# Moving a weight split from VectorE and ScalarE to GpSimd, and cutting two tiles into column halves

## The chip, the cores and the metric

The kernel runs on the 8 NeuronCores of one Trainium2 chip (two dies, cores 0 to 3 and 4 to 7), one sequence of 2048 tokens per core, with no traffic between cores. The metric is the device time of one execution, in microseconds (us), given by its slowest core. Engines: PE (TensorE, matmuls), ACT (ScalarE), DVE (VectorE), POOL (GpSimd), SP (SyncE, which issues nearly all DMAs).

## The reference

A "macaron" block on `x` of shape (8, 2048, 512), in float32:

```
def ffn(x):                                   # a soft decision tree of depth 8
    q = x @ Wq.T ; gate = sigmoid(q @ routers.T)          # 255 gates a token
    leaf_prob = product of gate or 1 - gate along each of 256 root-to-leaf paths
    return (leaf_prob @ leaf_values) @ Wout.T + Wout_b
def attn(x):                                  # a gated linear recurrence over time
    r = sigmoid(x @ Wa + ba) ; i = sigmoid(x @ Wx + bx)
    at = sigmoid(Lam) * exp(-r * log 8) ; bt = sqrt(1 - at * at) * (i * x)
    return y with y[t] = at[t] * y[t-1] + bt[t]
x = x + 0.5 * ffn(layernorm(x))
x = x + attn(layernorm(x))
x = x + 0.5 * ffn(layernorm(x))
```

## The kernel before

**Tiling.** A core's 2048 tokens are 16 tiles of 128 tokens, taken in five groups of 2, 4, 4, 4 and 2 tiles (`SIZES`, L27). Every group goes through three stages: ffn 1 (names with 1), the recurrence (2), ffn 3 (3). In the first ffn and the third the same two folded weights are used: w1 = routers times Wq, w2 = leaf values times Wout. In the recurrence the weights are `wa` and `wx`, each 512 x 512; chunk c of a gate is 128 of its output channels.

**Two parts of a number.** All big products run in fp16 on PE, with each operand split into a high part (`...h`) and a low part (`...l`, the rest that the high part leaves out): high times high, high times low and low times high are summed in PSUM. Weights are first multiplied by a power of two from their peak (`w_scale`). For the gate weights `gate_weights_hi(c)` on ACT (L657) writes `wah` and `wxh`, each scaled on the way, and `gate_weights_lo(c)` on DVE (L1198, working line L1137) writes `wal` and `wxl` as weight times scale minus high part. `wa_s` and `wx_s`, the raw weights, lie in the buffers `decay` and `state`, which the recurrence takes later.

**Order of work.** Nothing is planned at run time: every engine has a list written out by hand, and semaphores tie the lists together. PE's is `ORDER` (L71). Around the change it goes: `w2` (1, 0) to (1, 3), the second half of w2, in fp32; `leaves1` and `ffn1` of group 0; `peaks`, `rows1` and `scales` mixed; `logits1` (1, 0) and (1, 1); `rows2` (0, 0) to (0, 3), which transposes the normalised rows of group 0; `pair` 0, the first chunk of both gates, r and i, in 24 matmuls of 256 columns; `r` (0, 1) and `i` (0, 1), 12 matmuls each; `leaves1` (1, 0) and (1, 1), which transpose the leaf probabilities of group 1; `ffn1` (1, 0) to (1, 3).

**Who feeds `pair` 0.** ACT normalises the two tiles (`norm_row(2, 0, t)`, L609), then for each of four column chunks k of the transposed rows writes the high part and a float32 copy (`rows_hi`, L620 to L628), then does the tanh of the gates of group 1 (`tanh_1(1, 0)` and (1, 1), L591). POOL subtracts the low parts (`columns_lo(2, 0, k)`, L428). POOL's list there is: `row_scales(1, 2)`, `row_shift(2, 0)`, four `normalise_row(1, 2, t)` (L419), four `columns_lo(2, 0, k)`, four `columns_lo(1, 2, k)`. DVE's list there is: `rows1_lo`, two row statistics, three transposes of squares, `gate_weights_lo(0)` and (1), a transpose, a row statistic, `tree_1(1)` (the tree of group 1, L976 to L1005, which waits for the two tanhs), and later `gate_weights_lo(2)` and (3).

**w2.** The product of leaf half j lies in bank 2 + j (`w2_products`, L1493). ACT makes the high part (`w2_hi(j)`, L674), DVE the low part (`w2_lo(j)`, L1195), and the first ffn tile waits for both halves (L1638).

**The end.** The last tile, `ffn3` (4, 1), is six matmuls of 512 columns into one bank, then one DVE instruction (`finish`, L1070), then one store of 256 KB from SP (`store(15, 1)`).

## Time and profile before

| | |
|---|---|
| median of 2 runs | 256.11 us (255.51 to 256.71) |
| profiled execution, its own time | 255.9 us |
| span of its slowest core (core 3) | 253.8 us, the others 251.3 to 253.7 us |
| PE busy | 242.0 us, 95% of the span |
| DVE, ACT, POOL busy | 189.6, 175.9, 95.2 us |
| share of the chain that ended last | PE 78%, ACT 8%, DMA 4%, DVE 3%, POOL 2% |

The span runs from the first to the last instruction of a core; the execution's own time has some 2 us around it. The clock column of a view is the share of full speed that was granted to PE. A wait is put down to the instruction that ended it.

### The profile page before, as it was taken

How to read it: one execution, taken by the hardware profiler on the slowest of the kernel's cores; microseconds unless marked ns; L12 is line 12 of the kernel's file. 1: busy time of each engine (PE TensorE's matmuls, PEld its weight loads, DVE VectorE, ACT ScalarE, POOL GpSimd, SP SyncE). 2: the span in 40 equal slices, each digit the busy share in tenths (PEclk: the TensorE clock that was granted, in tenths of full speed). 3: DMA queues.
4: the chain of work that ended last, by engine and by line, in shares of the span. 5: the costliest groups of instructions: out<-in, count | busy, mean ns of one | idle time of the engine just before them, and what ended most of it. 6: DMA issues, size and time to landing. Idle time of an engine off the chain costs nothing.

```text
span 253.8 us, 3985 instructions; the slowest of 8 cores (251.3 to 253.8 us)
## 1 busy us (share of the span) xinstructions
PE 242.0 (95%) x1348; PEld 149.6 (59%) x1348; DVE 189.6 (75%) x472; ACT 175.9 (69%) x303; POOL 95.2 (38%) x131
## 2 busy tenths in 40 slices
PE   5899879999999999999999999999999999999984
PEld 5785447765873446654445844446665888677641
DVE  4559778889879914676893978783958968992993
ACT  5206999974559689567779648768878889878120
POOL 1250097507526770205638012466304045083100
PEclk9999999888888888888888888888888889999999
DMA  6999910190062600513030071600030720022126
GB/s 134 251 300 337 310 77 4 18 226 8 0 142 42 151 0 0 116 52 84 0 83 3 0 167 14 154 0 0 2 84 0 165 86 0 1 85 83 59 109 248
DMA packets 11829, 22.80 MB, mean 90 GB/s; under 512 B 1185, under 2 KB 2977, under 8 KB 11554
## 3 DMA queue, kind: packets, MB, share of 16 engines
q1 hardware_dynamic: 11664, 22.55, 32.6%
q8 instruction: 11, 0.18, 0.3%
q14 instruction: 8, 0.07, 0.1%
q10 hardware_dynamic: 146, 0.01, 0.0%
HBM read 9.44 MB, written 4.19 MB: 54 GB/s over the span
## 4 chain that ended last, share of the span: by engine, by line
PE 78%; ACT 8%; DMA 4%; DVE 3%; issue 2%; POOL 2%; SPq 1%; ACTq 0%; POOLq 0%
PE psum L1518 44%; PE psum L1524 22%; DMA norm<-in_w_q 4%; PE psum L1500 3%; PE psum L1469 2%; PE psum L1620 2%; PE psum L1574 2%; POOL n3l L428 1%; DVE prob L999 1%; ACT squares L531 1%; ACT n3h L617 1%; ACT wah L655 1%; ACT wxh L655 1%; ACT leaf1h L545 1%; PE psum L1612 1%
## 5 line engine op out<-in xcount | busy, mean ns | idle before, releaser
L428 POOL TENSOR_TENSOR n2l<-cols,n2h 128x512 f16<-128x512 f32 (+1 forms) x20 | 19.0, 980 | 35.9 <-ACT n2h L617 33.8
L609 ACT ACTIVATE norm<-resid,shift,rstd 128x512 f32<-128x512 f32 x32 | 27.9, 933 | 3.5 <-POOL shift L401 3.5
L954 DVE BATCH_NORM_STATS2 stats<-resid 128x6 f32<-128x512 f32 x42 | 27.0, 679 | 4.1 <-DMA resid<-in_x 3.9
L1518 PE MATMUL psum<-n2h,wxh 128*128 128x512 f16 (+1 forms) x80 | 29.5, 381 | 0.0
L1518 PE MATMUL psum<-n2h,wxl 128*128 128x512 f16 (+1 forms) x80 | 29.5, 381 | 0.0
L1518 PE MATMUL psum<-n2h,wal 128*128 128x512 f16 (+1 forms) x80 | 29.4, 384 | 0.0
L1518 PE MATMUL psum<-n2h,wah 128*128 128x512 f16 (+1 forms) x80 | 29.4, 384 | 0.0
L391 POOL TENSOR_SCALAR var_eps<-moments 128x4 f32<-128x4 f32 (+1 forms) x15 | 4.4, 291 | 64.4 <-DVE moments L959 62.8
L972 DVE TENSOR_TENSOR resid<-psum,resid 128x512 f32<-128x512 f32 x16 | 10.3, 682 | 18.7 <-PE psum L1620 18.7
L1524 PE MATMUL psum<-n2l,wah 128*128 128x512 f16 (+1 forms) x80 | 22.1, 384 | 0.2 <-POOL n2l L428 0.2
L1524 PE MATMUL psum<-n2l,wxh 128*128 128x512 f16 (+1 forms) x80 | 22.1, 381 | 0.0
L591 ACT ACTIVATE gate<-psum,scales 128x512 f32<-128x512 f32 x16 | 10.9, 692 | 15.0 <-PE psum L1524 11.2
L581 ACT ACTIVATE tanh_i<-psum,columns_s,scales 128x512 f32<-128x512 f32 (+1 forms) x20 | 13.6, 690 | 9.6 <-PE psum L1524 9.5
L551 ACT ACTIVATE tanh_r<-psum,columns_s,scales 128x512 f32<-128x512 f32 (+1 forms) x20 | 13.5, 691 | 8.7 <-PE psum L1524 8.6
L428 POOL TENSOR_TENSOR n1l<-norm,n1h 128x512 f16<-128x512 f32 (+1 forms) x12 | 13.3, 1136 | 13.4 <-ACT n1h L617 13.4
L1059 DVE TENSOR_TENSOR_SCAN state<-decay,carry,state 128x512 f32<-128x512 f32 (+1 forms) x16 | 17.9, 1161 | 0.0
L999 DVE SCALAR_TENSOR_TENSOR prob<-gate,prob 128x8 f32<-128x8 f32 (+5 forms) x100 | 16.0, 202 | 1.7
L1070 DVE SCALAR_TENSOR_TENSOR resid<-psum,scales,resid 128x512 f32<-128x512 f32 x16 | 11.6, 746 | 7.4 <-PE psum L1524 7.4
L1518 PE MATMUL psum<-w2h,leaf1h 128*128 128x512 f16 x36 | 15.2, 423 | 1.3 <-DVE w2l L1195 0.6
L1518 PE MATMUL psum<-w1h,n3h 128*128 128x256 f16 x64 | 15.8, 285 | 0.2 <-ACT tanh_i L581 0.2
L1518 PE MATMUL psum<-w1l,n3h 128*128 128x256 f16 x64 | 15.8, 285 | 0.0
L428 POOL TENSOR_TENSOR n3l<-norm,n3h 128x512 f16<-128x512 f32 (+1 forms) x12 | 11.6, 995 | 10.8 <-ACT n3h L617 10.8
(160 smaller groups left out, 608.3 us busy)
## 6 DMA issues: line engine op xcount, KB each, us to landing
norm<-squares SPq DMA_DIRECT2D x16, 256.0 KB, 4.4
out_x<-resid SPq DMA_DIRECT2D x7, 512.0 KB, 3.0
resid<-in_x SPq DMA_DIRECT2D x3, 1024.0 KB, 17.6
cols<-squares_b SPq DMA_DIRECT2D x12, 256.0 KB, 4.5
norm<-in_w_q SPq DMA_DIRECT2D x4, 256.0 KB, 9.5
resid<-in_x SPq DMA_DIRECT2D x2, 512.0 KB, 6.1
norm<-in_w_out SPq DMA_DIRECT2D x2, 512.0 KB, 11.1
state<-in_w_x SPq DMA_DIRECT2D x1, 1024.0 KB, 19.4
```

The source lines that it names most:

```text
L428: nc.gpsimd.tensor_tensor(split_view(nl[n][:, k, :], g), by_token(columns_of(n, g), g, k), split_view(nh[n][:, k, :], g), ALU.subtract).th ...
L551: nc.scalar.activation(tanh_r[c % 2][:, tokens(g)], psum[:, gate_bank(g, c, 0), tokens(g)], ACT.Tanh, bias=ba_half[:, c:c + 1], scale=act_ ...
L581: nc.scalar.activation(tanh_i[c % 2][:, tokens(g)].rearrange("p (q t j) -> p t q j", q=QUADS, t=SIZES[g]), split_view(psum[:, gate_bank(g, ...
L591: nc.scalar.activation(gates[:, 2 * j:2 * j + 2, :].rearrange("p t n -> p (t n)"), psum[:, banks[j], :], ACT.Tanh, scale=act_scale[:, W_1: ...
L609: nc.scalar.activation(to, of, ACT.Identity, bias=shift[n][:, at:at + 1], scale=rstd[n][:, at:at + 1]).then_inc(normed[n], 1)
L954: nc.vector.bn_stats(stats[n][:, at, :], resid[:, at, :]).then_inc(stat[n], 1)
L972: nc.vector.tensor_tensor(row, psum[:, BANKS["y", g][t], :].rearrange("p (k j r) -> p k r j", k=KD, r=QUADS), row, ALU.add).then_inc(added ...
L999: nc.vector.scalar_tensor_tensor(under[:, :, :, side], t, sign_of, probs[:, 0:size, n:2 * n], ALU.add, ALU.mult)\
L1059: nc.vector.tensor_tensor_scan(state[:, c, tokens(g)], decay[:, c, tokens(g)], state[:, c, tokens(g)], carry[:, c:c + 1] if g else 0.0, AL ...
L1070: nc.vector.scalar_tensor_tensor(resid[:, at, :], psum[:, BANKS["ffn3", g][t], :], ffn_scale, resid[:, at, :], ALU.mult, ALU.add).then_inc ...
L1518: nc.tensor.matmul(o, *pairs_[q], start=(q == 0), stop=False)
L1524: last = nc.tensor.matmul(o, *pairs_[q], start=False, stop=stop)
```

## The change

The split of `wx` is done in three steps on three engines: POOL multiplies `wx_s` by its scale in place, in four chunks; ACT copies each to fp16 as the high part, after `norm_row(2, 0, 1)` and before `rows_hi(2, 0, 0)`; POOL subtracts. DVE no longer touches `wx`. The first low part is made ahead of `columns_lo(2, 0, 0)`, the three others right behind `columns_lo(2, 0, 3)`. The second half of w2 is computed in two column halves, the second one in bank 7, and each is split on its own. The last tile is computed, added and stored in two column halves.

```diff
+    LAST_BANKS = (BANKS["ffn3", LAST][-1], BANKS["leaves3", LAST][0])
+    W2_SPLITS = [(0, 2, slice(0, D)), (1, 3, slice(0, D // 2)), (1, 7, slice(D // 2, D))]
@@ SP
+            def store_half(h):
+                at, col = ALL_TILES - 1, slice(h * D // 2, (h + 1) * D // 2)
+                sp.wait_ge(added3, ALL_TILES + h)
+                sp.dma_start(out_t[:, at, col], resid[:, at, col]).then_inc(stored, 16)
-            store(15, 1)
+            store_half(0)
+            store_half(1)
@@ POOL
+            def scale_wx(c):
+                ch = slice(c * P, c * P + P)
+                pool.wait_ge(scale_known, GATES_READY)
+                nc.gpsimd.tensor_scalar(wx_s[:, :, ch], wx_s[:, :, ch], w_scale[:, W_X:W_X + 1], 0.0,
+                                        ALU.mult, ALU.add).then_inc(wx_scaled, 1)
+            def wx_weights_lo(c):
+                ch = slice(c * P, c * P + P)
+                pool.wait_ge(wx_hi, c + 1)
+                nc.gpsimd.tensor_tensor(wxl[:, :, ch], wx_s[:, :, ch], wxh[:, :, ch], ALU.subtract).then_inc(wx_lo, 1)
             for t in range(4):
                 normalise_row(1, 2, t)
             for t in range(4):
+                scale_wx(t)
+            wx_weights_lo(0)
+            for t in range(4):
                 columns_lo(2, 0, t)
+            for t in range(1, 4):
+                wx_weights_lo(t)
             for t in range(4):
                 columns_lo(1, 2, t)
@@ ACT
-                weights_hi(GATES_READY, [(wah[:, :, ch], wa_s[:, :, ch], W_A), (wxh[:, :, ch], wx_s[:, :, ch], W_X)])
+                weights_hi(GATES_READY, [(wah[:, :, ch], wa_s[:, :, ch], W_A)])
+            def wx_weights_hi(c):
+                ch = slice(c * P, c * P + P)
+                act.wait_ge(wx_scaled, c + 1)
+                nc.scalar.activation(wxh[:, :, ch], wx_s[:, :, ch], ACT.Copy).then_inc(wx_hi, 1)
             w2_hi(0)
             mean_row(2, 3)
             w2_hi(1)
+            w2_hi(2)
...
             norm_row(2, 0, 0)
             norm_row(2, 0, 1)
+            for t in range(4):
+                wx_weights_hi(t)
             for t in range(4):
                 rows_hi(2, 0, t)
@@ DVE
+                    if g < 2:
+                        dve.wait_ge(wx_lo, KD if g else SIZES[0])
+            def finish_half(h):
+                g, t, at, col = LAST, SIZES[LAST] - 1, ALL_TILES - 1, slice(h * D // 2, (h + 1) * D // 2)
+                dve.wait_ge(ffn3, at + 1 + h)
+                nc.vector.scalar_tensor_tensor(resid[:, at, col], psum[:, LAST_BANKS[h], col], ffn_scale,
+                                               resid[:, at, col], ALU.mult, ALU.add).then_inc(added3, 1)
-                weights_lo(GATES_SPLIT + c, [(wal[:, :, ch], wa_s[:, :, ch], wah[:, :, ch], W_A),
-                                             (wxl[:, :, ch], wx_s[:, :, ch], wxh[:, :, ch], W_X)])
+                weights_lo(GATES_SPLIT + c, [(wal[:, :, ch], wa_s[:, :, ch], wah[:, :, ch], W_A)])
-            w2_lo(0)
-            w2_lo(1)
+            for t in range(3):
+                w2_lo(t)
@@ PE
+                chunks, col = ((part,), slice(0, D)) if j == 0 else (
+                    (part % 2 * 2, part % 2 * 2 + 1), slice(part // 2 * D // 2, (part // 2 + 1) * D // 2))
+                bank = W2_SPLITS[-1][1] if (j, part // 2) == (1, 1) else W2_BANKS[j]
-                        pe.wait_ge(w_lo, GATES_SPLIT + c)
+                        pe.wait_ge(*((wx_lo, c + 1) if i else (w_lo, GATES_SPLIT + c)))
+            def last_tile(g, t):
+                lh, ll = leaf3_parts(g)
+                tok = slice(t * P, t * P + P)
+                for h, bank in enumerate(LAST_BANKS):
+                    take(bank, (added3, FIRST[g] + t + 1 + h))
+                    col = slice(h * D // 2, (h + 1) * D // 2)
+                    last, = products([psum[:, bank, col]],
+                                     [[(lh[:, k, tok], w[:, k, col]) for k in range(KL) for w in (w2h, w2l)]],
+                                     [[(ll[:, k, tok], w2h[:, k, col]) for k in range(KL)]])
+                    last.then_inc(ffn3, 1)
```

## Rows read from the trace of the kernel before

**Rows 1.** Spans and granted PE clock of cores 0 and 3.
```profile
core 0: 252.5 us, clock 0.878
...
core 3: 253.8 us, clock 0.881
```

**Rows 2.** PE's waits on core 3: total us, times, longest us.
```profile
PE psum L1449 <- DVE sign_row L941: 2.9, 1, 2.9
...
PE psum L1574 <- DVE leaf L999: 0.7, 1, 0.7
```

**Rows 3.** Stretches of core 3: length, busy of PE, PEld, DVE, ACT, POOL, clock, DMA.
```profile
46.50:47.00 0.50, 0.50 (x6) 0.39 (x5) 0.50 (x1) 0.50 (x2) 0.00 (x0) 0.91 0.00 0
...
207.00:208.00 1.00, 1.00 (x11) 1.00 (x10) 0.41 (x1) 1.00 (x3) 1.00 (x2) 0.98 0.42 164
```

**Rows 4.** The same view of core 0.
```profile
12.00:14.00 2.00, 1.79 (x9) 1.23 (x7) 1.10 (x1) 0.00 (x0) 1.73 (x4) 0.99 0.95 259
...
174.00:176.00 2.00, 2.00 (x11) 0.84 (x10) 0.84 (x1) 1.76 (x4) 1.92 (x3) 0.94 0.00 0
```

**Rows 5.** Timeline of core 3, ACT: start us, us, what, idle before and releaser.
```profile
31.19 0.69 ACT L674 ACTIVATE w2h<-psum,w_scales 128x512 f16<-128x512 f32 x1 [0.57 <-PE psum L1500]
...
43.46 2.44 ACT L609 ACTIVATE norm<-resid,shift,rstd 128x512 f32<-128x512 f32 x2
...
46.50 0.38 ACT L545 ACTIVATE n2h<-psum 128x256 f16<-128x256 f32 x1 [0.60 <-PE psum L1612]
...
48.62 1.34 ACT L591 ACTIVATE gate<-psum,scales 128x512 f32<-128x512 f32 x2
```

**Rows 6.** Timeline of core 3, POOL.
```profile
42.16 3.02 POOL L419 TENSOR_SCALAR norm<-resid,neg_mean,rstd 128x512 f32<-128x512 f32 x4
47.31 2.90 POOL L428 TENSOR_TENSOR n2l<-cols,n2h 128x256 f16<-128x256 f32 x4 [2.13 <-ACT cols L627]
...
234.95 0.67 POOL L428 TENSOR_TENSOR n3l<-squares_b,n3h 128x256 f16<-128x256 f32 x1 [0.28 <-ACT squares_b L627]
```

**Rows 7.** Durations by line on core 3, POOL: min/median/max ns, first and last start.
```profile
L419 POOL TENSOR_SCALAR norm<-resid,neg_mean,rstd x16: 767/868/1308, 12.5 to 119.9; 128x512 f32<-128x512 f32 x16
...
L428 POOL TENSOR_TENSOR n1l<-norm,n1h x12: 668/1156/1598, 56.8 to 135.4; 128x512 f16<-128x512 f32 x8, 128x256 f16<-128x256 f32 x4
```

**Rows 8.** Timeline of core 3, DVE.
```profile
45.10 0.71 DVE L1137 SCALAR_TENSOR_TENSOR wal<-decay,scales,wah 128x512 f16<-128x512 f32 x1
...
52.97 0.69 DVE L1004 SCALAR_TENSOR_TENSOR leaf<-gate,leaf 128x512 f32<-128x512 f32 x1
...
57.04 1.65 DVE L1137 SCALAR_TENSOR_TENSOR wxl<-state,scales,wxh 128x512 f16<-128x512 f32 x1
...
219.29 1.80 DVE L999 SCALAR_TENSOR_TENSOR prob<-gate,prob 128x8 f32<-128x8 f32 x10
...
234.81 2.20 DVE L999 SCALAR_TENSOR_TENSOR prob<-gate,prob 128x8 f32<-128x8 f32 x10
```

**Rows 9.** Chain that ended last on core 3: start us, us, engine and line.
```profile
43.63 0.87 PE psum L1518 x8
...
50.27 0.44 PE psum L1524 x2
...
53.85 0.54 PE psum L1574 x4
...
249.16 0.86 PE psum L1518 x4
...
250.50 0.75 DVE resid L1070
```

**Rows 10.** DVE's groups by shape, 20 to 75 us of core 3: busy us, mean ns.
```profile
L1016 DVE TENSOR_TENSOR leaf1l<-psum,leaf1h 128x256 f16<-128x256 f32 x2 | 0.8, 420 | 0.3 <-ACT leaf1h L545 0.3
```

**Rows 11.** DMA issues of core 3: KB each, median us from issue to landing.
```profile
out_x<-resid SPq DMA_DIRECT2D x7, 512.0 KB, 3.0
...
out_x<-resid SPq DMA_DIRECT2D x2, 256.0 KB, 2.2
```

More of the change, by code:

```diff
@@ L194, in macaron_kernel @@
             "peak_moved", "scale_made", "scale_spread", "scale_known", "w_hi", "w_lo"))
-        w2_hi_made, w2_lo_made = map(sem, ("w2_hi", "w2_lo"))
+        w2_hi_made, w2_lo_made, wx_scaled, wx_hi, wx_lo = map(sem, ("w2_hi", "w2_lo", "wx_scaled", "wx_hi", "wx_lo"))
         W1_READY, W2_READY, GATES_READY = 1, 2, 3
@@ L374, in _ @@
             store(14, 1)
-            store(15, 1)
-            sp.wait_ge(stored, 16 * ((ALL_TILES - SIZES[LAST]) // 2 + SIZES[LAST]))
+            store_half(0)
+            store_half(1)
+            sp.wait_ge(stored, 16 * ((ALL_TILES - SIZES[LAST]) // 2 + SIZES[LAST] + 1))
         @block.gpsimd
@@ L669, in w1_hi, with w2_hi @@
                 weights_hi(W1_READY, [(w1h[:, :, 0:NODES], psum[:, W1_BANKS, 0:NODES], W_1)])
-            def w2_hi(j):
+            def w2_hi(i):
+                j, bank, col = W2_SPLITS[i]
                 act.wait_ge(w2_scaled, KL)
-                act.wait_ge(w2_product, j + 1)
-                nc.scalar.activation(w2h[:, j, :], psum[:, W2_BANKS[j], :], ACT.Copy, scale=w2_scales[:, j:j + 1])\
+                act.wait_ge(w2_product, i + 1)
+                nc.scalar.activation(w2h[:, j, col], psum[:, bank, col], ACT.Copy, scale=w2_scales[:, j:j + 1])\
                   .then_inc(w2_hi_made, 1)
@@ L1191, in w1_lo, with w2_lo @@
                 weights_lo(W1_SPLIT, [(w1l[:, :, 0:NODES], psum[:, W1_BANKS, 0:NODES], w1h[:, :, 0:NODES], W_1)])
-            def w2_lo(j):
-                dve.wait_ge(w2_hi_made, j + 1)
-                nc.vector.scalar_tensor_tensor(w2l[:, j, :], psum[:, W2_BANKS[j], :], w2_scales[:, j:j + 1],
-                                               w2h[:, j, :], ALU.mult, ALU.subtract).then_inc(w2_lo_made, 1)
+            def w2_lo(i):
+                j, bank, col = W2_SPLITS[i]
+                dve.wait_ge(w2_hi_made, i + 1)
+                nc.vector.scalar_tensor_tensor(w2l[:, j, col], psum[:, bank, col], w2_scales[:, j:j + 1],
+                                               w2h[:, j, col], ALU.mult, ALU.subtract).then_inc(w2_lo_made, 1)
             def gate_weights_lo(c):
                 ch = slice(c * P, c * P + P)
-                weights_lo(GATES_SPLIT + c, [(wal[:, :, ch], wa_s[:, :, ch], wah[:, :, ch], W_A),
-                                             (wxl[:, :, ch], wx_s[:, :, ch], wxh[:, :, ch], W_X)])
+                weights_lo(GATES_SPLIT + c, [(wal[:, :, ch], wa_s[:, :, ch], wah[:, :, ch], W_A)])
             b_peak()
@@ L1433, in _ @@
             finish(4, 0)
-            finish(4, 1)
+            finish_half(0)
+            finish_half(1)
         @block.tensor
@@ L1491, in spread_scales, with w2_products @@
                   .then_inc(scale_spread, 1)
-            def w2_products(j, chunks):
-                if chunks[0] == 0:
+            def w2_products(j, part):
+                if part == 0:
                     pe.wait_ge(*((differences, 1) if j else (loaded_leaves, 16)))
                     take(W2_BANKS[j], (w2_lo_made, j + 1))
+                if (j, part) == (1, KD // 2):
+                    take(W2_SPLITS[-1][1], (w2_lo_made, W2_PARTS))
+                chunks, col = ((part,), slice(0, D)) if j == 0 else (
+                    (part % 2 * 2, part % 2 * 2 + 1), slice(part // 2 * D // 2, (part // 2 + 1) * D // 2))
+                bank = W2_SPLITS[-1][1] if (j, part // 2) == (1, 1) else W2_BANKS[j]
                 for k in chunks:
@@ L1499, in w2_products @@
                         pe.wait_ge(loaded_wout[k // 2], 16)
-                    last = nc.tensor.matmul(psum[:, W2_BANKS[j], :], leaves_t[:, k, j * P:j * P + P],
-                                            wout_t[:, k, :], start=(k == 0), stop=(j == 1 and k == KD - 1))
+                    last = nc.tensor.matmul(psum[:, bank, col], leaves_t[:, k, j * P:j * P + P],
+                                            wout_t[:, k, col], start=(k == 0), stop=(j == 1 and k == KD - 1))
                     if j == 0 and k == KD - 1:
@@ L1637, in ffn1_tile @@
                 if g == t == 0:
-                    pe.wait_ge(w2_lo_made, KL)
+                    pe.wait_ge(w2_lo_made, W2_PARTS)
                 ffn_out(g, t, BANKS["ffn1", g], leaf1h, leaf1l, leaf1_hi, leaf1_lo, ffn1, added1)
+            def last_tile(g, t):
[8 more added lines that the diff above has]
+                    last.then_inc(ffn3, 1)
             def ffn3_tile(g, t):
+                if FIRST[g] + t == ALL_TILES - 1:
+                    last_tile(g, t)
+                    return
                 ffn_out(g, t, BANKS["ffn3", g], *leaf3_parts(g), leaf3_hi, leaf3_lo, ffn3, added3)
@@ L1683, in w2_product_part @@
             def w2_product_part(j, k):
-                w2_products(j, (k,))
+                w2_products(j, k)
             work = {"logits1": logits1_pair, "logits3": logits3_pair, "leaves1": leaves1_half, "leaves3": leaves3_half,
```

1 line of the change is left out of this document (added).

## The prediction

> **What bounds the kernel now.** I read the spans and the clock of each core first, then PE's waits, then the timelines of ACT, POOL and DVE around `pair` 0 and the tail. PE's list is fixed and PE is nearly always at work, so a time is gained or lost only where PE waits, or after its last matmul. Core 3 is the slowest with 253.8 us; core 0 takes 252.5 us at the same mean clock [rows 1]. The reader is to see that the clock falls and rises once. On core 3 it falls inside the stretch whose mean is 0.91, which with levels 1.00 and 0.81 puts the fall at about 46.8, and it rises at about 207.1 [rows 3]; on core 0 it falls at about 13.9 and rises at about 174.6 [rows 4]. The low stretch is 160 to 161 us long on both, wherever it lies. Core 3 does the early stages, where PE waits for others anyway, at full speed, and more of its dense work at 0.81; that fits its being the slowest, and I follow it.
>
> Before `pair` 0, ACT is just in time: it ends the two `norm_row` at 45.90, starts the first high part of the transposed rows at 46.50 and the first tanh at 48.62 [rows 5]. POOL ends `normalise_row(1, 2, 3)` at 45.18, idles 2.13 us, and ends `columns_lo(2, 0, 3)` at 50.21 [rows 6]; PE's last two products of the pair are released by it at 50.27 [rows 9]. The tree of group 1 ends at 53.66 [rows 8]. PE transposes leaf half 0 from 53.85 for 0.54 us, so it needs the end of the tree, for half 1, at 54.39 [rows 9]: 0.73 us of slack.
>
> **w2 in halves.** The fp32 matmuls have the same columns in total. On PE, columns are what costs: 8 fp16 matmuls of 256 columns took 0.87 us and 4 of 512 took 0.86 us [rows 9]. Nothing is added there. The first half's split hides in the 0.57 us in which ACT waited for the product [rows 5]. After the last product ACT now needs a 256-column instruction, 0.38 us, in place of 0.69 us [rows 5], and DVE likewise 0.42 [rows 10] for some 0.7. The ACT chain behind it is what leads on to the norm rows: **-0.3**, between 0 and -0.6 (both gains in series). If ACT's later entries end at something else, this gain is gone.
>
> **wx on POOL.** POOL's norm rows now end at 44.9. Behind them stand four new one-input instructions of 512 columns; four such took 3.02 us [rows 6], at least 0.767 each [rows 7]: end 47.9. In that time DVE makes its two `wal` chunks (in the row one stands at 45.10, behind transposes that now end 0.3 earlier) [rows 8]. What POOL and DVE cost each other shows in another pair: `wxl` took 1.65 us where `wal` took 0.71 [rows 8], and a POOL subtraction then took 1.598 us against a median of 1.156 [rows 7], so 0.44 for one DVE instruction. For two, the cost lies between 0 and 0.9; I take 0.6, which puts the end of the scaling at 48.5. By the Trainium skill, GPSIMD Engine Reference, section "1. Specifications", GpSimd shares its SBUF interfaces with VectorE and contends with VectorE instructions that have two SBUF inputs; by that rule the two `wal` chunks delay the scaling, and this term is not zero. The trace agrees for POOL's two-input form, in the pair just read.
>
> ACT's fourth high part follows for about 0.7 us (the ACT instruction of 512 columns in [rows 5]) and ends at 49.2, and only then come the high parts of the rows, at 46.50 before: **+2.65** for the rows, and so for the two tanhs queued behind them, which start at 51.3. POOL makes `wxl` chunk 0 in 1.16 us [rows 7], to 49.7; the first column copy is there by then (49.2 plus two steps of 0.3 to 0.4), and four `columns_lo` take 2.90 us [rows 6] to 52.7 to 52.8, against 50.21. PE's `pair` 0 ends 2.6 later. Both chains, through POOL and through ACT, give the same. What ACT and DVE save (a scaling on ACT and a `wxl` on DVE per chunk) lies in front of these waits or beside PE and buys nothing.
>
> **The tree beside POOL.** Right behind `columns_lo` POOL now makes three `wxl` chunks, 3 x 1.16 = 3.5 us, and at the same moment DVE starts `tree_1(1)`, whose steps read two SBUF operands. Its ten small steps take 1.80 us with POOL idle and took 2.20 us where POOL did one subtraction of 0.67 us beside them [rows 6, 8]: 0.6 us lost per us of POOL. For 3.5 us that is 2.1; I take +2.0, between 0.4 (one collision as in the row) and 3.0. The tree then ends at 53.66 + 2.65 + 2.0 = 58.3, PE needed it at 54.39: **+3.9** for PE. Its 0.73 of slack is used up. Only beyond that is something else late; `columns_lo(1, 2, 0)`, next on POOL, follows ACT's conversions, which wait for PE and shift with it. `i` (0, 1) needs chunk 1 of `wxl`, done by 54 to 54.5 when PE gets there at 54.5.
>
> **What comes back.** If the low clock stretch keeps its 160 us, the shifted work behind 207.1 runs at full speed: 0.19 x 3.9 = 0.7 at most. ACT sets part of the chain there, so I take **-0.5**, between 0 and -0.7.
>
> **The tail.** The last DVE instruction, 0.75 us [rows 9], becomes a half of 0.42 [rows 10]; the first half comes between it and the tile before. Gain 0.33. The store of 256 KB takes 2.2 us to land, 512 KB 3.0 us [rows 11], so 128 KB between 1.4 (half the last halving more) and 2.2; I take 1.8, a gain of 0.4. SP issues one DMA more, 0.6 us ahead of the last, which doesn't delay it. **-0.7**, between -0.3 and -1.0.
>
> **The sum.** 3.9 - 0.5 - 0.7 = +2.7, the w2 gain being inside the 3.9. The profiled execution took 255.9 us: 258.6 us. It stands 0.2 under the median of the two runs, 256.11 us, which moves nothing here. The six cores with the early clock fall meet the same queue later and would have to lose 1.1 us more than core 3 to overtake it; I count core 3.
>
> **Rivals.**
> (1) *POOL and DVE hardly collide.* Only the queueing stays: 2.05 (no 0.6) and no stretched tree beyond its slack; with -0.4 back and -0.7 that is +1.0, so 256.9. For it: DVE's steps are short. Against it: 1.65 against 0.71 [rows 8]. 25%.
> (2) *The wait does not form, faster.* POOL had 2.13 us idle [rows 6]; if the scaling and chunk 0 fit in, only -0.3 and -0.7 are left: 254.9. The place is between POOL's 44.9 and PE's pair at about 47; it decides from five instructions in 2.1 us, 0.43 each, where the least in the trace is 0.767 [rows 7]. 12%, mostly for a mistake of mine in the lists.
> (3) *PE's clock falls to half.* PE now idles some 3 us before `pair` 0 and again before the leaf transposes. At half of full speed 8 matmuls of 256 take 1.74 us and not 0.87, so the 48 of pair, r and i take 10.4 us from 49.7 and end at 60.1; the transposes start 6.2 later than 53.85, 2.3 more than forecast; if the next tiles are slow too, 3 to 4: 261 to 262.5 us. It decides from whether the gaps are long enough. Against it: PE waited 2.9 us at the start [rows 2] and core 0's stretch behind it still shows full clock, 0.99, until the fall to 0.81 [rows 4]. The Trainium skill, TensorE: Matmul & The Clock Gate, section "What's actually happening", has the clock at 1.2 GHz after PE idled and at 2.4 GHz after sustained work; no row here shows that level after such a gap. 8%.
> (4) *Splitting brings nothing:* two halves cost as much as they save at w2 and at the end. Then +3.6: 259.5. 7%.
>
> **Chances and range.** The forecast has 48%. Its own range, from the bounds of the three largest terms, is 257.3 to 260.2. The range that holds 8 in 10 takes in rivals 1 and 4 and leaves out most of 2 and 3: 255.8 to 260.4 us. What tells a change from none here is about 2%, 5.1 us: under 251.0, over 261.2. No case gives the first, so 0.02; the second needs rival 3 or all upper bounds at once, 0.07; within, 0.91.
>
> **What would show it.** POOL's scaling as four instructions of about 0.77 us, one or two near 1.2, ending near 48.5 on the slowest core. ACT's rows starting 2 to 3 us later with waits for POOL before each `wxh`. PE waiting for POOL before `pair` 0, and for DVE before the leaf transposes. `tree_1(1)` taking 5 to 6 us and not 3.7. The low clock as long as before. A last DVE instruction of about 0.42 us and a landing under 2 us. The prediction is wrong if POOL's five new instructions are done before the column copies, or if the tree keeps its length.

## The result and the profile after

The changed kernel takes 260.34 us (median of 12 runs, 257.79 to 261.12), the kernel before, run beside it, 255.91 us (median of 10, 254.81 to 257.04). The ratio is 1.0158, with a 95% interval of 1.0125 to 1.0192: about 4.0 us slower (4.4 by the medians), inside the predicted range of 255.8 to 260.4, but only 0.06 us below its upper end, and 1.7 us over the predicted 258.6. That it lies inside is in part luck.

The profiled execution took 257.79 us, the shortest of the twelve. Spans and mean granted clock of three of its cores, to hold beside [rows 1]:

```profile
core 3: 255.5 us, clock 0.878
...
core 6: 236.9 us, clock 0.986
core 7: 234.7 us, clock 0.993
```

Cores 6 and 7 never went to 0.81 in this run and so show what the same program takes without that stretch. Cores 0 to 5 (254.5 to 255.8 us) all fall to 0.81 at 13 to 16 us, as core 0 did before; against the cores of that kind before (0, 1, 4 to 7: 251.3 to 252.7) they lose 3.0 us.

The timeline of POOL on core 3 (start us, us, what, idle before and releaser) answers to [rows 6]:

```profile
46.09 3.02 POOL L429 TENSOR_SCALAR norm<-resid,neg_mean,rstd 128x512 f32<-128x512 f32 x4 [0.30 <-DVE n1l L1051]
49.09 3.66 POOL L444 TENSOR_SCALAR state<-state,scales 128x512 f32<-128x512 f32 x4
52.71 1.15 POOL L450 TENSOR_TENSOR wxl<-state,wxh 128x512 f16<-128x512 f32 x1
54.10 2.56 POOL L438 TENSOR_TENSOR n2l<-cols,n2h 128x256 f16<-128x256 f32 x4 [0.23 <-ACT cols L653]
56.61 3.39 POOL L450 TENSOR_TENSOR wxl<-state,wxh 128x512 f16<-128x512 f32 x3
```

The four scalings take 3.66 us where four one-input instructions took 3.02 in the line above: 0.64 lost beside two `wal` chunks. ACT on the same core, to hold beside [rows 5]:

```profile
50.34 0.63 ACT L690 ACTIVATE wxh<-state 128x512 f16<-128x512 f32 x1 [1.71 <-POOL state L444]
51.45 1.96 ACT L690 ACTIVATE wxh<-state 128x512 f16<-128x512 f32 x3 [0.47 <-POOL state L444]
53.32 0.36 ACT L571 ACTIVATE n2h<-psum 128x256 f16<-128x256 f32 x1
```

The high parts of the rows start at 53.32, 7.23 us behind POOL's start on its norm rows (46.09); before they started 4.34 us behind it (46.50 against 42.16 [rows 5, 6]): 2.9 us later. DVE shows the collision on either side [rows 8]:

```profile
49.03 1.81 DVE L1180 SCALAR_TENSOR_TENSOR wal<-decay,scales,wah 128x512 f16<-128x512 f32 x2
...
56.79 1.07 DVE L1031 TENSOR_SCALAR prob<-gate 128x4 f32<-128x4 f32 x2 [4.75 <-ACT gate L617]
57.90 3.48 DVE L1034 SCALAR_TENSOR_TENSOR prob<-gate,prob 128x8 f32<-128x8 f32 x10
61.41 0.76 DVE L1034 SCALAR_TENSOR_TENSOR leaf<-gate,prob 128x256 f32<-128x256 f32 x2
62.21 0.69 DVE L1039 SCALAR_TENSOR_TENSOR leaf<-gate,leaf 128x512 f32<-128x512 f32 x1
```

The ten small steps take 3.48 us and not 1.80, the two before them 1.07; both stretches lie under POOL's three subtractions (56.61 to 60.00). The tree is 6.1 us long. POOL's three subtractions are not stretched: 3.39 us together, against 3 x 1.156 [rows 7].

What PE waited for on core 3 (engine, line, releaser: us in total, times, longest), 44 to 70 us:

```profile
PE psum L1568 <- POOL wxl L450: 2.1, 1, 2.1
PE psum L1624 <- DVE leaf L1034: 0.4, 1, 0.4
```

And its clock behind the first of these waits (window, length, PE busy, granted clock, DMA share, GB/s):

```profile
55.00:56.00 1.00, 1.00 (x8) 0.56 0.76 174
56.00:57.00 1.00, 1.00 (x6) 0.50 0.81 279
57.00:58.00 1.00, 1.00 (x7) 0.50 0.90 209
58.00:59.00 1.00, 1.00 (x8) 0.63 0.99 328
```

There it is, the level that no row of the kernel before showed after a gap: 0.50, the lower of the two levels, 1.2 GHz, for some 3.4 us. Every core has such a stretch in this profile: 0, 2, 3 and 4 behind the wait for POOL, 1, 5, 6 and 7 behind the one for the tree. The tail, DVE and then SP's stores (KB each, us to landing), beside [rows 9, 11]:

```profile
252.07 0.47 DVE L1114 SCALAR_TENSOR_TENSOR resid<-psum,scales,resid 128x256 f32<-128x256 f32 x1
252.71 0.48 DVE L1114 SCALAR_TENSOR_TENSOR resid<-psum,scales,resid 128x256 f32<-128x256 f32 x1 [0.17 <-PE psum L1574]
...
out_x<-resid SPq DMA_DIRECT2D x1, 256.0 KB, 2.2
out_x<-resid SPq DMA_DIRECT2D x2, 128.0 KB, 2.0
```

The last instruction is 0.48 us instead of 0.75; the landing of half the bytes is 0.2 us shorter, not 0.4.

### The profile page after: what moved, and what is told of

Same layout as the page of the kernel before. It is cut to its first block, busy times and chain, and to the rows that moved or that the text cites. A ratio compares the mean times of both kernels' runs of the same rounds, so it can differ in the third digit from the quotient of the medians.

```text
span 255.8 us, 4022 instructions; the slowest of 8 cores (234.7 to 255.8 us)
## 1 busy us (share of the span) xinstructions
PE 241.5 (94%) x1362; PEld 153.0 (60%) x1362; DVE 188.9 (74%) x470; ACT 175.9 (69%) x304; POOL 102.0 (40%) x139
## 4 chain that ended last, share of the span: by engine, by line
PE 71%; ACT 9%; DVE 7%; POOL 4%; issue 4%; DMA 4%; SPq 1%; ACTq 0%; POOLq 0%
PE psum L1568 39%; PE psum L1574 19%; DMA norm<-in_w_q 4%; PE psum L1550 3%; DVE prob L1034 3%; PE psum L1624 2%; PE psum L1670 2%; PE psum L1513 2%; POOL state L444 1%; POOL n3l L438 1%; POOL norm L429 1%; SPq L310 1%; DVE n1l L1051 1%; ACT n3h L643 1%; DVE leaf L1034 1%
## 5 line engine op out<-in xcount | busy, mean ns | idle before, releaser
L1568 PE MATMUL psum<-n2h,wah 128*128 128x512 f16 (+1 forms) x80 | 28.1, 369 | 2.1 <-POOL wxl L450 2.1
L1568 PE MATMUL psum<-n2h,wxh 128*128 128x512 f16 (+1 forms) x80 | 28.5, 369 | 0.0
L1568 PE MATMUL psum<-n2h,wxl 128*128 128x512 f16 (+1 forms) x80 | 28.5, 369 | 0.0
L1568 PE MATMUL psum<-n2h,wal 128*128 128x512 f16 (+1 forms) x80 | 28.1, 369 | 0.0
L1574 PE MATMUL psum<-n2l,wxh 128*128 128x512 f16 (+1 forms) x80 | 21.2, 368 | 0.0
L1574 PE MATMUL psum<-n2l,wah 128*128 128x512 f16 (+1 forms) x80 | 21.0, 368 | 0.0
L607 ACT ACTIVATE tanh_i<-psum,columns_s,scales 128x512 f32<-128x512 f32 (+1 forms) x20 | 13.6, 688 | 8.6 <-PE psum L1574 8.5
L1034 DVE SCALAR_TENSOR_TENSOR prob<-gate,prob 128x8 f32<-128x8 f32 (+5 forms) x100 | 17.6, 218 | 1.7
L438 POOL TENSOR_TENSOR n1l<-norm,n1h 128x512 f16<-128x512 f32 (+1 forms) x12 | 12.8, 1094 | 12.7 <-ACT n1h L643 12.7
L999 DVE SCALAR_TENSOR_TENSOR resid<-psum,scales,resid 128x512 f32<-128x512 f32 x16 | 11.8, 742 | 7.6 <-PE psum L1574 7.5
L1568 PE MATMUL psum<-w2h,leaf1h 128*128 128x512 f16 (+1 forms) x38 | 16.0, 425 | 1.1 <-DVE w2l L1239 0.6
L1568 PE MATMUL psum<-w2l,leaf1h 128*128 128x512 f16 (+1 forms) x38 | 16.1, 427 | 0.0
L429 POOL TENSOR_SCALAR norm<-resid,neg_mean,rstd 128x512 f32<-128x512 f32 x16 | 15.4, 1000 | 0.5 <-DVE n1l L1051 0.3
## 6 DMA issues: line engine op xcount, KB each, us to landing
norm<-in_w_out SPq DMA_DIRECT2D x2, 512.0 KB, 12.7
```

Source lines behind the costliest of these rows:

```text
L429: nc.gpsimd.tensor_scalar(to, of, neg_mean[n][:, at:at + 1], rstd[n][:, at:at + 1], ALU.add, ALU.mult).then_inc(normed[n], 1)
L438: nc.gpsimd.tensor_tensor(split_view(nl[n][:, k, :], g), by_token(columns_of(n, g), g, k), split_view(nh[n][:, k, :], g), ALU.subtract).th ...
L607: nc.scalar.activation(tanh_i[c % 2][:, tokens(g)].rearrange("p (q t j) -> p t q j", q=QUADS, t=SIZES[g]), split_view(psum[:, gate_bank(g, ...
L999: nc.vector.scalar_tensor_tensor(resid[:, at, :], psum[:, BANKS["ffn1", g][t], :], ffn_scale, resid[:, at, :], ALU.mult, ALU.add).then_inc ...
L1034: nc.vector.scalar_tensor_tensor(under[:, :, :, side], t, sign_of, probs[:, 0:size, n:2 * n], ALU.add, ALU.mult)\
L1568: nc.tensor.matmul(o, *pairs_[q], start=(q == 0), stop=False)
```

## The experiments

The twelve runs went to three chips on which many cores stayed at full clock. So beside the ratios two measures are used. One is the mean span of the cores with a mean clock over 0.96, against the kernel before on the same chip (229.99 us over 226 core executions with runs 1 to 4, 231.28 over 28 with runs 5 to 8, there of cores 0 to 3 alone, 229.51 over 28 with runs 9 to 12). Behind a mean, brackets give the number of core executions and the standard error. The other is a stretch read on PE in each profile: **T**, from the start of the last eight row transposes ahead of the pair to the start of the leaf transposes of group 1. T holds everything that the second gate weight does here, and it repeats to 0.03 us over cores at full clock: 7.02 to 7.05 us with the weight as before (all cores of runs 2 to 4), 12.29 to 12.57 in the changed kernel. **E** is what is left of the span behind T.

**The theory.** (1) POOL's queue ahead of the column copies and (2) POOL beside the tree make the loss; (3) the half clock comes, but the wait for the tree hides it. **Rivals:** the half clock carries a good part of the loss; the tree would have had slack, only the queue counts; the halves take part in it.

### Each part alone

```diff
+e1, to before: scale_wx, wx_weights_hi, wx_weights_lo, their entries in POOL's and ACT's lists and their waits
+e2, to before: W2_SPLITS in w2_products, w2_hi, w2_lo; last_tile, finish_half, store_half
+e3, to before: last_tile, finish_half, store_half
+e4, to before: W2_SPLITS in w2_products, w2_hi, w2_lo
```

> The kernel before with one part of the change, the second gate weight (scaled in place and subtracted by GpSimd); w2 and the last tile stay whole. Theory: all of the loss is here, in three pieces read from the changed kernel's trace: the norm rows 2 us later behind GpSimd's scaling, the tree of group 1 about 2.4 us longer beside three GpSimd subtractions, and one stretch of some 3.4 us at a granted clock of 0.50 behind the gap in TensorE's work. 4.3 to 5.0 us over the kernel before (ratio 1.017 to 1.020), somewhat more than the whole change. Rival A (the halves cost as much as they save): 4.0 us, as the whole change. Rival B (part of the loss comes from the halves): under 3.5 us.

Measured: ratio 1.0227 (1.0173 to 1.0281), from two executions of the four; mean span of a core 235.27 us (28 core executions, standard error 0.16) against 229.99, +5.3, over the 4.3 to 5.0 expected. The whole loss and more is here. T is 12.29 to 12.57 us on all eight cores. The first two rows are PE's waits on core 0 (44 to 62 us), the last two the windows of core 1:

```profile
PE psum L1542 <- POOL wxl L440: 3.1, 1, 3.1
PE psum L1598 <- DVE leaf L1022: 1.1, 1, 1.1
...
52.00:54.00 2.00, 2.00 (x11) 0.50 0.75 235
...
62.00:64.00 2.00, 2.00 (x6) 0.50 0.02 4
```

At full clock PE comes earlier to the pair, so the same queue costs it 3.06 us and not 2.1: the loss is larger where the clock is higher. All 28 core executions have a mean clock of 0.983 to 0.993 where the kernel before mostly has 0.997 to 1.000. Twenty, with 0.993, took 235.07 us; eight, with 0.983 to 0.986, took 235.78. In the profile the latter are cores 1 and 3, with a stretch at 0.50 behind either gap; their E is 177.4 and 177.0 us. That of cores 0, 2, 4, 6 and 7, with one stretch behind the first gap, is 175.4 to 176.2, and that of core 5, with one behind the second gap alone, 176.5. From the leaf transposes of group 1 to those of group 2 PE takes 18.00 us on the five, 19.45 on cores 1 and 3 and 19.10 on core 5: a stretch behind the second gap costs 1.1 to 1.5 us, in the open.

> The kernel before with the other two parts, w2's latter half and the last tile in column halves; the second gate weight as before. Theory: both are small gains in series, w2 0.2 to 0.3 and the tail 0.4 to 0.5: 0.5 to 0.8 us under the kernel before (ratio 0.997 to 0.998). By the prediction's own terms -1.0 (-0.3 and -0.7, ratio 0.996). Rival (splitting brings nothing): 1.000 within 0.001. No stretch at a clock of 0.50.

Measured: ratio 0.9982 (0.9950 to 1.0014), mean span 229.61 (100 core executions, 0.08), -0.4. No difference by the ratio; by the mean of the cores a gain smaller than expected. And one core has a stretch at 0.50, where none was expected, though nothing of the second gate weight is changed here: on core 6 PE waited 1.9 us for a load of `in_w_q` up to 12.95, the clock was 0.50 from 13.6 for 3.4 us, and its span is 231.4 us against 228.3 to 229.6.

> The kernel before with only the last tile in column halves. Theory: last VectorE instruction 0.48 us where it was 0.75, a last landing of 2.0 us where it was 2.2, together 0.4 to 0.5 us (ratio 0.998). The prediction's term was 0.7 (0.9973). Rival: the first half's instruction or the sixteen-queue store stands in the way, and nothing is gained (1.000).

Measured: ratio 0.9976 (0.9947 to 1.0004), mean span 229.60 (90, 0.08), -0.4. The tail is all that the halves bring. The last DVE instruction and the stores, first of e3, then of e4, where the last tile is whole:

```profile
226.15 0.48 DVE L1085 SCALAR_TENSOR_TENSOR resid<-psum,scales,resid 128x256 f32<-128x256 f32 x1 [0.17 <-PE psum L1539]
out_x<-resid SPq DMA_DIRECT2D x2, 128.0 KB, 2.2
```

```profile
227.00 0.75 DVE L1074 SCALAR_TENSOR_TENSOR resid<-psum,scales,resid 128x512 f32<-128x512 f32 x1 [0.54 <-PE psum L1535]
out_x<-resid SPq DMA_DIRECT2D x2, 256.0 KB, 2.2
```

0.27 us of it is the instruction. The store of half the bytes lands no sooner here (2.2 and 2.2). E is 175.5 to 176.3 us in e3 and 176.0 to 176.7 in e4.

> The kernel before with only the latter half of w2 in column halves. Theory: ACT's instruction behind the last product is 0.47 us and not 0.70, VectorE's 0.48 and not about 0.7; the norm rows come 0.2 to 0.3 us earlier and with them the end: ratio 0.999. Rival: ACT's later entries wait for something else, and the end does not move (1.000).

Measured: ratio 0.9978 (0.9946 to 1.0011), mean span 229.99 (88, 0.08) against 229.99: nothing, the rival, on cores at full clock. The instructions do what they should, `w2h` is 0.47 us and not 0.69, and the profile says where their 0.3 us goes. PE's row transposes of group 1, e3 (w2 whole) first, then e4:

```profile
37.37 1.09 PE L1627 MATMUL psum<-ident,norm 128*128 128x128 f32 x8
```

```profile
38.15 1.09 PE L1623 MATMUL psum<-ident,norm 128*128 128x128 f32 x8 [0.30 <-POOL norm L421]
```

With w2 whole PE never waited here. With it in halves PE and ACT come 0.3 earlier and PE waits exactly that for POOL's norm rows of group 1. These hang on the statistics of the rows, not on w2. The same wait stands in the changed kernel on the cores at full clock (0.31 on core 6). On cores that have already fallen to 0.81 PE is slower and does not wait there. From its restart behind `scales` in the second half of w2 to the row transposes ahead of the pair it took 20.35 us on all six such cores before and 20.14 on all six after: there the halves do bring 0.2 us. Core 3 before falls later; there it is 18.66 us, as in e3.

### The half clock: fill the gaps

> The changed kernel itself, on the chip of the next three, as their base. If the chip leaves the clock at full speed as it did in the four runs before this one, the parts should add: the second gate weight alone gave +5.3 us in the mean span of a core, the halves -0.4, so +4.9 us over the kernel before; where the clock falls to 0.81 for 160 us, +4.0.

Measured: 236.00 us (24 core executions of one die, 0.16) against 231.28, +4.7, as the parts add up. T 12.29 to 12.57. The other die had levels of its own in these four runs, so only T is used there.

```diff
-("rows2", 0, 3), ("pair", 0), ("r", 0, 1), ("i", 0, 1), ("leaves1", 1, 0)
+("rows2", 0, 3), ("busy", 22), ("pair", 0), ("r", 0, 1), ("i", 0, 1), ("busy", 18), ("leaves1", 1, 0)   # e6
+("rows2", 0, 3), ("busy", 12), ("pair", 0), ("r", 0, 1), ("i", 0, 1), ("busy", 8), ("leaves1", 1, 0)    # e9
```

> The changed kernel with 22 unused identity products of 128x128 ahead of the pair, in the gap where TensorE waits 3.06 us for GpSimd, and 18 ahead of the leaf transposes of group 1, where it waits for the tree (their result goes to a bank that nobody reads; some 0.11 us each at full clock). Theory: they end before what TensorE waits for, and no stretch at a granted clock of 0.50 follows. The stretch behind the first gap is hidden by the wait for the tree (this wait goes from 1.1 to 1.4 up to about 2.8 to 3.1 us, and the leaf transposes start when they did); only the stretch behind the second gap, which costs 1.7 us where it comes, is won: mean span of a core 0.3 to 0.6 us under the changed kernel, slowest core 1.0 to 1.7 under. Rival A (the half clock carries the loss in full, both stretches on the path): 1.7 us or more on every core. Rival B (the half clock is no matter, or comes whatever TensorE does): no change.

Measured: 239.21 us (24, 0.23), 3.2 us over the changed kernel. My error: the filling was priced with a transpose. Of PE on core 0:

```profile
47.45 5.08 PE L1503 MATMUL psum<-ident 128*128 128x128 f32 x44
...
50.00:54.00 4.00, 4.00 (x38) 1.00 0.89 203
54.00:58.00 4.00, 4.00 (x39) 1.00 0.69 176
```

One such product runs as two records of 0.115 us, so 22 ran over a gap of 3.06 us by 2 us, and the second filling likewise (T 15.04). It decides nothing about the time, but it shows the clock: in these windows, and on all eight cores, no stretch at 0.50 follows where PE doesn't idle.

> The changed kernel with unused identity products again, but as many as the two gaps hold: 12 ahead of the pair and 8 ahead of the leaf transposes of group 1, 0.23 us each as the longer filling showed (22 took 5.08 us, and not the 0.11 each that I had taken from transposes). Theory: no stretch at a clock of 0.50 in either gap's wake, and the filling ends before what TensorE waits for. From the start of the pair to the leaf transposes it is 8.2 us on every core (after: 8.19 to 8.46, the end of the tree), and the 1.7 us of the cores with a stretch behind the second gap are gone: 0.3 to 0.8 us less in the mean span of a core than the changed kernel, which stood 5.0 us over the kernel before: +4.2 to +4.7. Rival (the stretch behind the first gap is on the path too): +3.3 or less.

Measured on the two cores at full clock of the profile: no stretch at 0.50 up to the last microseconds, T 12.33 and 12.30 us. PE on core 3:

```profile
50.17 0.27 PE L1568 MATMUL psum<-n2h,wah 128*128 128x256 f16 x1 [0.39 <-POOL wxl L450]
...
58.36 1.35 PE L1624 MATMUL psum<-ident,leaf 128*128 128x128 f32 x8 [0.81 <-DVE leaf L1034]
```

From the pair to the leaf transposes it is 8.19 us, the same as in the changed kernel with a stretch inside (8.19 to 8.47). The stretch behind the first gap costs at most 0.27 us: the tree sets the time. The changed kernel's profile has it at 0.81 too: 8.20 us on cores 0, 2 and 3 with the stretch (8.47 on core 4) and on cores 1 and 5 without it. E is 175.3 and 175.5. The mean span is +4.8 over the kernel before (6 core executions, 0.19), no less than the changed kernel on its own chip (+4.7): the 0.3 to 0.8 that I expected from the second stretch is not to be seen across chips. So the theory's price for it is not confirmed here; the rival (+3.3 or less) is out. On cores that had fallen to 0.81 the filling ran into the pair (T 12.7), and 256.74 us there (34, 0.14) is no test.

### The tree: what runs beside it

```diff
-POOL: scale_wx(0..3), wx_weights_lo(0), columns_lo(2, 0, 0..3), wx_weights_lo(1..3)
+POOL: scale_wx(0..3), columns_lo(2, 0, 0..3)                                                           # e7
+DVE:  row_stats(1, 3, 2), wx_weights_lo(0), wx_weights_lo(1), tree_1(1)                                # e7
+DVE:  gate_weights_lo(2), wx_weights_lo(2) ... gate_weights_lo(3), wx_weights_lo(3)                    # e7
+POOL: scale_wx(0), wx_weights_lo(0), columns_lo(2, 0, 0..3), scale_wx(1..3), wx_weights_lo(1..3)       # e8
-ACT:  wx_weights_hi(0..3), rows_hi(2, 0, 0..3), tanh_1(1, 0), tanh_1(1, 1)
+ACT:  wx_weights_hi(0), rows_hi(2, 0, 0..3), tanh_1(1, 0), tanh_1(1, 1), wx_weights_hi(1..3)           # e8
+POOL: scale_wx(0..3), wx_weights_lo(0), columns_lo(2, 0, 0..3), wx_weights_lo(1),
+      pool.wait_ge(tree1, 2 * TREE), wx_weights_lo(2), wx_weights_lo(3)                                # e10, e11
+ORDER: ("rows2", 0, 3), ("busy", 12), ("pair", 0)                                                      # e11
```

> The changed kernel with the low parts of the second gate weight subtracted by VectorE again (from the weight that GpSimd scaled in place), so that GpSimd does nothing beside the tree of group 1. Theory (the collision of GpSimd's subtractions with the tree costs about 2.3 us): the tree takes 3.7 us and not 6.1, GpSimd's column copies come 1.2 us earlier, the leaf transposes 2.5 to 3.3 us earlier; mean span of a core 2.2 to 3.2 us under the changed kernel. The norm rows still come late behind GpSimd's scaling, so 2 us or more over the kernel before remain. Rival (only the queue behind GpSimd counts, the tree would have had slack): 0.5 to 1.2 us under the changed kernel, from the column copies alone.

Measured: 237.53 us (36, 0.18), 1.5 us over the changed kernel, where I had expected 2.2 to 3.2 under it. POOL and DVE on core 0:

```profile
46.35 4.62 POOL L444 TENSOR_SCALAR state<-state,scales 128x512 f32<-128x512 f32 x4
...
55.30 1.80 DVE L1031 SCALAR_TENSOR_TENSOR prob<-gate,prob 128x8 f32<-128x8 f32 x10
```

The tree is whole again (1.80). But DVE's subtractions now lie beside the scaling, which takes 4.62 us, 1.6 more than alone and 1.0 more than in the changed kernel, and PE's gap grows from 3.06 to 3.74. With the tree short nothing hides the half clock: six cores are at T 11.4 to 11.8, two with a second stretch right behind the first at 12.5 and 12.9. And VectorE, loaded as before the change, is late with the tree of group 2: PE waits 1.8 us for it, another stretch at 0.50 follows on five of eight cores (at 78 to 84 us), and E is 178.3 to 178.8 on the first die (175.9 to 177.9 in e5). So the collision was moved, not removed.

> The changed kernel with the same work in another order: GpSimd scales only chunk 0 of the second gate weight ahead of the column copies and the other three behind them, and ScalarE makes their high parts behind the first pair of tanhs. Theory (the queue in front of the rows costs 3 us at the pair): the pair starts 2 to 2.5 us earlier and TensorE's wait ahead of it is under 1 us, with no half clock behind it; but GpSimd now works 5.8 us beside the tree, which stays as long or gets up to 1 us longer. Mean span of a core 1.5 to 2.5 us under the changed kernel. Rival (the tree's end is set by GpSimd's backlog rather than by when it starts, so what the rows gain the tree gives back): within 0.7 us of the changed kernel.

Measured: 235.46 us (24, 0.19), 0.5 under the changed kernel: the rival. The pair starts 1.65 us earlier against the transposes, the tree gives back 0.75 (T 11.39 to 11.43), and on some cores E is longer. POOL and DVE on core 1:

```profile
50.79 2.04 POOL L444 TENSOR_SCALAR state<-state,scales 128x512 f32<-128x512 f32 x3
52.80 3.42 POOL L450 TENSOR_TENSOR wxl<-state,wxh 128x512 f16<-128x512 f32 x3
...
50.94 5.63 DVE L1036 SCALAR_TENSOR_TENSOR prob<-gate,prob 128x8 f32<-128x8 f32 x10
```

Ten steps of 1.80 us take 5.63 beside 5.3 us of POOL: 3.8 lost, 0.7 us for each us of POOL, as in the changed kernel. POOL's scalings, one input each, block the tree as its subtractions do, and again they are not stretched (0.68 us each). Here a second chunk's low part is late too (1.5 us at `i` (0, 1)).

> The changed kernel with GpSimd's low parts of chunks 2 and 3 held back until the tree of group 1 is done, so that only chunk 1 (1.16 us) runs beside the tree. Theory: the tree takes 4.4 to 4.8 us where it took 6.1. But the stretch at half clock behind the first gap, which the long tree hid, now comes onto the path: pair to leaf transposes 7.6 to 7.9 us on cores that have it (6.09 in the kernel before, 8.2 to 8.46 in the changed one), 6.7 to 7.0 without. Mean span of a core 0.4 to 1.0 us under the changed kernel, so +4.0 to +4.6 over the kernel before. Rival (clock no matter, the tree alone set the time): 1.4 to 1.7 us less, +3.3 to +3.6.

Measured: 232.09 us (10, 0.24) against 229.51, +2.6: 2.1 under the changed kernel, more than even the rival allowed. DVE and then POOL on core 1:

```profile
52.38 1.08 DVE L1033 TENSOR_SCALAR prob<-gate 128x4 f32<-128x4 f32 x2 [4.74 <-ACT gate L619]
53.49 1.79 DVE L1036 SCALAR_TENSOR_TENSOR prob<-gate,prob 128x8 f32<-128x8 f32 x10
...
52.20 1.16 POOL L450 TENSOR_TENSOR wxl<-state,wxh 128x512 f16<-128x512 f32 x1
```

Only the first two steps collide: 1.08 us, and they end 0.10 after POOL's one subtraction (53.36). The tree is 4.4 us long, T 10.61 to 10.65 on three cores without any stretch and 10.85 on one that has it: 0.2 us is what a stretch of 3.4 us at half clock costs behind this short tree at full clock, as the rest of it falls into the wait for the tree. My own sum had the pair's matmuls at 6.09 us; 0.85 of that were waits for the column copies, which slow matmuls soak up. Two cores had two stretches in a row (half clock from 49.3 to 56.1 on core 0) and T 12.14 and 12.25: there it costs 1.6 us. At 0.81 less of a stretch is hidden: cores 4 and 5 have one, and from the pair to the leaf transposes they take 7.6 and 7.4 us, where e11 takes 6.30 without. Over the cores at 0.81 the span is 255.57 us (30, 0.30) against 252.30 (56, 0.08), +3.3.

> Both: low parts of chunks 2 and 3 behind the tree, and 12 unused identity products in the gap ahead of the pair. Theory: no stretch at half clock, tree of 4.4 to 4.8 us, pair to leaf transposes 6.6 to 7.0 us: more than the two alone, 1.6 to 2.2 us under the changed kernel, +2.8 to +3.4 over the kernel before; what is left is the gap ahead of the pair (3.06 us). Rival (the two gains are of the same time): no better than the better of the two alone.

Measured: 231.90 us (8, 0.10), +2.4, and on cores that had fallen to 0.81 254.90 (32, 0.18) against 252.30 (56, 0.08), +2.6. T is 10.63 and 10.66 at full clock, 10.55 on the six others, and the leaf transposes have the same wait of 0.92 for the tree as in e10 without a stretch. The time is even under the +2.8 to +3.4 expected, but at full clock that is no more than e10 alone: the mean is 0.2 us lower, with errors of 0.24 and 0.10, so no difference is shown. So there the gains are nearly the same time, against my expectation. At 0.81 it is 0.7 us under e10, with errors of 0.30 and 0.18, as fits the stretch that costs more there.

### A version that could beat both

```diff
 before + the halves of e2
 POOL: columns_lo(2, 0, 3), + pool.wait_ge(tree1, 2 * TREE), + scale_wx(2), + scale_wx(3), columns_lo(1, 2, 0..3),
       row_scales(2, 1), row_shift(2, 1), row_scales(1, 3), + wx_weights_lo(2), + wx_weights_lo(3)
 ACT:  gate_weights_hi(2) and (3) without wxh; + wx_weights_hi(2), + wx_weights_hi(3) behind gate_weights_hi(3)
 DVE:  gate_weights_lo(2) and (3) without wxl
```

> A version meant to beat both: the kernel before with the two halves of the change that gained (w2 and last tile), and of the second gate weight only chunks 2 and 3 given to GpSimd, which scales them when the tree of group 1 is done and subtracts them behind its scales for group 3, where it idled 5.6 us; chunks 0 and 1 stay as before, so that nothing stands ahead of the pair. Theory: no gap ahead of the pair, pair to leaf transposes 6.09 us as before, and VectorE, relieved of two subtractions, ends the tree of group 2 earlier (TensorE waits 0.7 us for it in the kernel before, 0.5 in the changed one): 0.5 to 1.0 us under the kernel before, ratio 0.996 to 0.998. Rival (GpSimd's subtractions collide with VectorE there as well and give it back): -0.4, as the halves alone, or worse.

Measured: 229.24 us (14, 0.21) against 229.51 (28, 0.14) at full clock, 252.44 (50, 0.15) against 252.30 (56, 0.08) at 0.81: no difference that these runs resolve, and under the 0.5 to 1.0 expected. Nothing stands ahead of the pair any more (T 7.03 and 7.06 us), and POOL's new work lies in its idle time on core 2:

```profile
54.37 1.38 POOL L444 TENSOR_SCALAR state<-state,scales 128x512 f32<-128x512 f32 x2 [3.56 <-DVE leaf L1040]
...
66.86 2.28 POOL L450 TENSOR_TENSOR wxl<-state,wxh 128x512 f16<-128x512 f32 x2
```

The wait for the tree of group 2 stays at 0.6 to 0.7. E is 175.3 us on both full-clock cores, against a mean of 176.0 in e3: two waits of PE are gone, for `n1l` (0.2 to 0.3) and for the scan (0.2 to 0.3). In the mean span this is not to be told from the halves alone. On the six cores at 0.81 those waits weren't there to be won: from the leaf transposes of group 1 to the end of the last matmul PE takes 190.95 to 191.58 us, and before it took 190.98 to 191.72 on cores of that kind.

## Why the prediction was right, and where it was not

- **The order of events: right, but for the clock.** The wait ahead of the pair, the tree that grows, the leaf transposes that wait for it. With the weight alone undone (e2) the loss is gone; alone (e1) it is whole.
- **POOL's scaling: right.** Predicted 3.02 + 0.6 us, measured 3.66. The collision costs both sides: two `wal` took 1.81 where one took 0.71 [rows 8].
- **The rows: right.** +2.65 with the w2 gain of 0.3 inside, so 2.95 without it, counted from POOL's norm rows; measured 2.9.
- **w2 in halves: wrong for the core that was followed.** The 0.3 inside the +2.65 is not there at full clock, and core 3 goes through this part at full clock. The step that failed is "the ACT chain behind it is what leads on to the norm rows": POOL's norm rows of group 1 end last, 0.3 us behind (e4). At 0.81 it is 0.2 us.
- **The tree beside POOL: mechanism right, size off.** Predicted +2.0 from 0.6 us a us of POOL; measured +2.4 (6.1 us against 3.7), 0.7 a us. e10 takes two of the three subtractions away and the tree falls to 4.4.
- **What PE loses: too small.** Predicted +3.9 for a core whose clock falls late. By the measured terms 2.9 + 2.4 - 0.73 = 4.6. T grew by 4.15 us on cores that fall early (7.35 on core 0 before, 11.50 on cores 0 and 3 after) and by 5.26 at full clock (7.04 to 12.30). I had counted one size of slack; it depends on how fast PE comes to the gap.
- **What comes back: cause right for cores at 0.81, size too small.** Predicted -0.5, at most -0.7. PE on core 0, before and then after, from the leaf transposes of group 1 on:

```profile
58.21 1.22 PE L1574 MATMUL psum<-ident,leaf 128*128 128x128 f32 x8
156.84 0.70 PE L1574 MATMUL psum<-ident,leaf 128*128 128x128 f32 x4
178.57 1.91 PE L1620 MATMUL psum<-ident,state 128*128 128x128 f32 x16
...
61.43 0.72 PE L1624 MATMUL psum<-ident,leaf 128*128 128x128 f32 x4 [0.43 <-DVE leaf L1034]
160.14 0.70 PE L1624 MATMUL psum<-ident,leaf 128*128 128x128 f32 x4
181.12 1.15 PE L1670 MATMUL psum<-ident,state 128*128 128x128 f32 x9
```

The changed kernel is 3.22 us later at the first of these, 3.30 at the second and 2.55 at the third: the 0.75 us come back where the clock rises (174.6 before, 173.7 after), and not ahead of it. The low stretch is 160.7 us long in one and 160.6 in the other, and 0.19 times T's growth of 4.15 us is 0.8. As means, it is 1.0 us for cores 0, 2, 3 and 4 after against the six cores that fell early before; 0.8 in e11, where T grew by 3.2; nothing in e12, where T didn't grow. VectorE's relief is no rival at 0.81: the changed kernel gains nothing on the kernel before ahead of the rise. At full clock, where no core falls, E is 0.7 us shorter as well (e9 to e12 against e3), and there the cause is another: VectorE, relieved of `wxl`, lets two waits of PE go.
- **The tail: half the size.** Predicted -0.7, measured -0.4 in e3. The instruction gave 0.27 of 0.33; the landing, taken as 1.8 us, was 2.0 to 2.2, the upper end of its bounds.
- **The rivals.** (1) *Hardly collide:* against it 3.48 for 1.80. (2) *The wait does not form:* it forms on every core. (4) *Splitting brings nothing:* true of w2 at full clock, not of the last tile. (3) *The clock falls to half:* I gave it 8% and argued that PE had waited 2.9 us at the start without it. It happens on every core of the changed kernel. The argument from one gap was weak: what followed that gap in the kernel before was no guide to what followed this one, and core 6 of e2 shows 0.50 behind a wait of 1.9 us at the start itself. The Trainium skill, TensorE: Matmul & The Clock Gate, section "What's actually happening", has 1.2 GHz after idling; these traces agree (0.50 behind gaps of 2.1 and 3.1 us). Yet its price was wrong as well: the 2.3 us on the path that the rival charged are 0.3 at most behind the first gap, since the tree is later still (e9), and 0.9 to 1.5 where a stretch lies behind the second (0.9 to 1.0 on cores 1 and 5 of the changed kernel, at 0.81).

**The sum again.** For a core that falls early the terms close: +4.15, -1.0 back, -0.4 tail, -0.2 w2, and +0.9 where a stretch lies behind the second gap. That is 2.6 or 3.5, and 3.0 was measured over such cores. For the late-falling core that sets the time no profile of the changed kernel exists, so its sum is an estimate. e10 has two such cores (4 and 5, fall at 46.6 and 46.8): PE idles 3.0 us ahead of the pair there, as at full clock, and starts the pair 4.1 us behind the row transposes. With the 8.2 to 8.5 us from the pair to the leaf transposes that every core of the changed kernel has, T would be 12.3 to 12.6 against 7.6 on cores 2 and 3 before: +4.7 to +5.0. Their E is 0.6 us shorter, tail included. Together +4.1 to +4.4, where the ratio gives +4.0 and the medians 4.4. A stretch behind the second gap may add to it; it isn't needed.

What stays open: why one core gets a stretch at 0.50 behind a gap and another doesn't, what a late-falling core of the changed kernel does in detail, and whether e12 is worth 0.3 us.

## What to carry to other kernels

Give idle GpSimd work only where the neighbour on VectorE's timeline can wait: each us of GpSimd beside a chain of short VectorE instructions cost that chain 0.7 us here. Moving the work to other places beside busy VectorE moved the cost (e7, e8); holding it back until the chain was done took it away (e10, e12). Ask of a queue that takes on work what stands behind it first: five instructions ahead of the column copies cost more than all that they freed. And a gain in one chain (w2) is worth nothing before the chain that ends just ahead of it (0.05 us, in e3) has been looked up: find the second-latest releaser before pricing the first.
